# Down-projection scales fetched with the zeros by one gather, and a fourth bank for the gate/up scales

## The chip, the cores and the metric

One Trainium2 chip, eight cores. Every core runs the same program on its share of the tokens and needs nothing from the others. The metric is the device time of the slowest core in microseconds (us), median of several runs. Engines: PE (TensorE, matmul), DVE (VectorE), ACT (ScalarE), POOL (GpSimd), SP (SyncE, which issues transfers).

## The reference

`x` is (4, 256, 512) f32. The layer is a "macaron": half a quantised feed-forward block, attention, half the same feed-forward block again.

```python
x = x + 0.5 * ffn(layernorm(x)); x = x + attn(layernorm(x)); x = x + 0.5 * ffn(layernorm(x))
# ffn: GPTQ weights of 4 bits, w = sc[g_idx] * (wq - (zq[g_idx] + 1))
inter = einsum('bsh,hf->bsf', x, w_gu)              # w_gu (512, 2*1376), 4 groups of rows
h = silu(inter[..., :1376]) * inter[..., 1376:]
y = einsum('bsf,fh->bsh', h, w_d)                   # w_d (1376, 512), 10 groups; g_idx is an input
# attn: one key/value head, 32 query heads of 16, ALiBi slopes, causal softmax, projection Wo
```

Both weights are unpacked and scaled on the chip, once, during the first feed-forward block, and kept in SBUF for the second. Products keep f32 accuracy by splitting each operand into a rounded high part and a low part (three matmuls for one).

## The kernel before

Two cores share a batch row. Each core does the first feed-forward block for all 256 tokens of its row, then attention and the second block for its own 128. Each engine has one in-order instruction list, written by hand; semaphores (`wait_ge`, `then_inc`) tie the lists together. Nothing reorders them.

**Start.** `x`, the packed words and the constants are loaded. DVE takes mean and variance of `x` (L694), ACT gives the inverse root, DVE refines it (L708, L711) and writes the normalised `xn` (L751). PE transposes it, ACT and DVE split it (`xt`). Small tables are made beside this: one-hot group selectors, their transposes on PE (L1137 for the down selectors), the scales and the scaled zeros of gate/up as rows in `sz3_sp`, and the down scales' low part on POOL (L474).

**First feed-forward block, blocks j = 0 to 10 of 128 hidden columns.** Block j needs two "units" u = 2j, 2j+1 of gate/up weights. For a unit PE spreads the scales over the rows with a selector matmul (L1067), DVE multiplies by the unpacked nibbles (L774), ACT rounds to the high part (L556), DVE makes the low part (L781). PE then does 12 matmuls for gate and 12 for up (L1099), each ended by one that subtracts the zeros (L1112); ACT takes silu (L571), DVE multiplies (`h_mul`, L802), ACT and DVE split h into `hs` (`h_high` L577, `h_low` L807), which has two buffers. The weights of the down product for block j go this way: DVE unpacks (`d_unpack`, L786), POOL subtracts the zeros (`down_sub`, L450) which an indirect DMA has gathered by group from DRAM (L462), DVE scales (`d_scale`, L794) by scales that PE has spread into a PSUM bank (L1077), ACT makes the high part (L565), POOL the low part (`down_low`, L454). PE does `down(j)` (L1122, six matmuls) two blocks later, after gate and up of block j+2.

Two waits matter for what follows: `down(j)` waits for `d_lo >= j+1`, that is for `down_low(j)`; and `h_high(j)` waits for `down_ok >= j-1`, that is for `down(j-2)`, since it reuses that buffer of `hs`. In the program before, POOL's loop is `down_sub(j+1)`, `down_low(j)`, gather, and `down_sub(j+1)` waits for `h_lo >= j+1`, that is `h_low(j)`.

After block 10 come matmuls on an idle operand (L1131, x20) while DVE normalises again, then attention and the second block.

## Time and profile before

| | us |
|---|---|
| three runs: lowest, median, highest | 150.41, 150.66, 151.96 |
| the profiled execution: its time | 151.4 |
| the profiled execution: span of its slowest core (core 3) | 149.6 |
| spans of all cores | 148.2 to 149.6 |
| mean granted TensorE clock of cores 2, 3 and 7 (share of full) | 0.998, 1.000, 1.000 |
| the same of the other five | 0.988 to 0.989 |

The span runs from the first to the last instruction of a core; the time has 1.8 us around it. Busy shares are averages over stages with different limits, so a stage is read from its own waits: the chain of waits tells which work ended last at each moment, the timeline gives one engine's instructions in order, with the idle time before each and who ended it. Where two instructions of an engine overlap in the timeline, the engine starts the next before the last has drained; start to start is then what one costs.

### The profile page before, as it was taken

The numbers are of one execution on the slowest core, as the hardware profiler recorded it, in microseconds if no ns is written. First come the engines' busy times: TensorE is split into PE (matmuls) and PEld (weight loads), VectorE is DVE, ScalarE is ACT, GpSimd is POOL, SyncE is SP. The second block draws the span as 40 slices with busy tenths as digits, with TensorE's granted clock in tenths as the row PEclk, the third lists the DMA queues.
The fourth block names the chain that finished last, engine by engine and source line by source line (L and its number), as shares of the span: only waits on it lengthen the run. The fifth ranks groups of instructions, "written<-read, shape, count | busy, mean of one in ns | idle before, by whom it ended". The sixth has DMA issues, their size and how long they took to land.

```text
span 149.6 us, 2768 instructions; the slowest of 8 cores (148.2 to 149.6 us)
## 1 busy us (share of the span) xinstructions
PE 137.3 (92%) x1072; PEld 110.9 (74%) x1072; DVE 97.7 (65%) x198; ACT 61.8 (41%) x129; POOL 51.4 (34%) x60
## 2 busy tenths in 40 slices
PE   6989958769999999999999799999799899999992
PEld 2446947759999989999974778875456378889992
DVE  6899679999979999976548226896436560221312
ACT  4255354254455165524450725469956010221110
POOL 8131603997678668725872900000000000000000
PEclk9999999999999999999999999999999999999999
DMA  7649990257446335411729000000000000000002
GB/s 126 150 107 238 230 267 15 36 122 165 123 119 112 86 84 91 112 65 24 276 56 220 11 20 0 4 0 0 4 0 4 0 0 4 0 0 0 0 0 70
DMA packets 6471, 11.01 MB, mean 74 GB/s; under 512 B 1003, under 2 KB 2691, under 8 KB 6455
## 3 DMA queue, kind: packets, MB, share of 16 engines
q1 hardware_dynamic: 5315, 7.88, 20.4%
q0 software_dynamic: 864, 2.82, 9.9%
q8 instruction: 8, 0.13, 0.4%
q10 hardware_dynamic: 280, 0.14, 0.3%
q14 instruction: 4, 0.03, 0.1%
HBM read 10.33 MB, written 0.35 MB: 71 GB/s over the span
## 4 chain that ended last, share of the span: by engine, by line
PE 74%; DVE 11%; ACT 6%; DMA 4%; issue 3%; SPq 1%; DVEq 0%; ACTq 0%
PE bank L1099 15%; PE bank L1392 10%; PE bank L1122 9%; PE bank L1418 5%; DMA x<-x 4%; PE bank L1131 4%; PE bank L1067 3%; PE bank L1303 3%; ACT qp L631 3%; PE bank L1211 3%; PE bank L1312 2%; PE bank L1259 2%; PE bank L1286 2%; DVE w_gu L781 1%; PE bank L1077 1%
## 5 line engine op out<-in xcount | busy, mean ns | idle before, releaser
L1099 PE MATMUL bank<-xt,w_gu 128*128 128x256 f32 (+1 forms) x240 | 31.7, 283 | 0.8 <-ACT sil L571 0.8
L1099 PEld LDWEIGHTS bank<-xt,w_gu 128*128 128x128 f32 (+1 forms) x240 | 30.7, 188 | 1.4 <-ACT w_gu L556 0.9
L450 POOL TENSOR_TENSOR raw_d<-raw_d,zd 128x512 int32<-128x512 int32 (+1 forms) x11 | 14.7, 1337 | 17.7 <-issue 10.2
L1122 PE MATMUL bank<-w_d,hs 128*128 128x512 f32 (+1 forms) x66 | 16.7, 393 | 0.0
L1392 PE MATMUL bank<-w_gu,xt 128*128 128x512 f32 (+1 forms) x72 | 16.4, 377 | 0.2 <-ACT xt L665 0.2
L1131 PE MATMUL bank<-idle_b 128*128 128x512 bf16 x55 | 14.9, 423 | 1.3 <-POOL idle_b L429 1.3
L454 POOL TENSOR_TENSOR w_d<-wf,w_d 128x512 fp32r<-128x512 f32 (+1 forms) x11 | 14.3, 1299 | 1.8 <-ACT w_d L565 1.8
L1392 PEld LDWEIGHTS bank<-w_gu,xt 128*128 128x128 f32 x72 | 13.0, 188 | 2.4 <-ACT xt L665 0.5
L781 DVE TENSOR_TENSOR w_gu<-bank,w_gu 128x512 fp32r<-128x512 f32 (+1 forms) x22 | 13.9, 673 | 0.6
L774 DVE TENSOR_TENSOR bank<-raw,bank 128x512 f32<-128x512 uint8 (+1 forms) x22 | 14.0, 676 | 0.3 <-PE bank L1067 0.2
L565 ACT CAST w_d<-wf 128x512 fp32r<-128x512 f32 (+1 forms) x11 | 6.8, 621 | 17.4 <-DVE wf L794 17.4
L1122 PEld LDWEIGHTS bank<-w_d,hs 128*128 128x128 f32 (+1 forms) x66 | 11.8, 188 | 2.1
L462 POOL DMA_INDIRECT zd<-down_zero_rows,gdi x11 | 11.0, 1003 | 5.8 <-issue 5.1
L556 ACT CAST w_gu<-bank 128x512 fp32r<-128x512 f32 (+1 forms) x20 | 11.4, 576 | 2.0 <-DVE bank L774 1.8
L1131 PEld LDWEIGHTS bank<-idle_b 128*128 128x128 bf16 x55 | 5.6, 107 | 8.6 <-issue 2.9
L1067 PE MATMUL bank<-sz_sp,sel_gu 72*128 72x256 f32 (+2 forms) x44 | 9.0, 289 | 1.2 <-DVE w_gu L781 1.2
L1030 DVE SCALAR_TENSOR_TENSOR h<-bank,rstd,sil 128x512 f32<-128x512 f32 (+1 forms) x3 | 2.1, 695 | 11.1 <-PE bank L1400 8.1
L577 ACT CAST hs<-hf 128x256 fp32r<-128x256 f32 (+1 forms) x11 | 4.5, 406 | 11.8 <-PE bank L1122 9.4
L1067 PEld LDWEIGHTS bank<-sz_sp,sel_gu 72*128 72x128 f32 (+1 forms) x44 | 7.0, 188 | 3.0 <-DVE w_gu L781 2.2
L786 DVE TENSOR_SCALAR raw_d<-raw_d,cp 128x512 int32<-128x512 int32 (+1 forms) x11 | 8.6, 780 | 0.0
L1418 PE MATMUL bank<-w_d,ht 128*128 128x256 f32 (+1 forms) x66 | 8.3, 282 | 0.0
L946 DVE TENSOR_REDUCE nm<-bank 128x2 f32<-128x512 f32 (+1 forms) x12 | 7.5, 684 | 1.1 <-PE bank L1259 1.1
(161 smaller groups left out, 233.4 us busy)
## 6 DMA issues: line engine op xcount, KB each, us to landing
raw_d<-qw_d SPq DMA_DIRECT2D x10, 256.0 KB
w_at<-w_qkv SPq DMA_DIRECT2D x1, 1088.0 KB, 6.8
w_out<-w_o SPq DMA_DIRECT2D x4, 256.0 KB, 5.1
x<-x SPq DMA_DIRECT2D x2, 256.0 KB, 4.2
raw<-qw_gu SPq DMA_DIRECT2D x2, 256.0 KB
raw<-qw_gu SPq DMA_DIRECT2D x2, 240.0 KB
raw<-qw_gu SPq DMA_DIRECT2D x2, 128.0 KB, 4.9
mask_f<-masks SPq DMA_DIRECT2D x1, 256.0 KB, 8.5
```

What stands on the lines that cost most here:

```text
L450: nc.gpsimd.tensor_tensor(q, q, zd[0:jw(j), j % NR, :], ALU.subtract).then_inc(d_q, 1)
L454: nc.gpsimd.tensor_tensor(w_d[0:jw(j), j, 1, :], wf[0:jw(j), j % 2, :], w_d[0:jw(j), j, 0, :].bitcast(F32), ALU.subtract).then_inc(d_lo, 1)
L462: nc.gpsimd.indirect_dma_start(zd[0:jw(j), j % NR, :], None, z_rows_dram, row).then_inc(zd_in[j % NR], 16)
L556: nc.scalar.copy(weights(0, u), product(u)).then_inc(gu_hi, 1)
L774: nc.vector.tensor_tensor(w, q, w, ALU.mult).then_inc(gu_w, 1)
L781: nc.vector.tensor_tensor(weights(1, u), product(u), weights(0, u).bitcast(F32), ALU.subtract).then_inc(gu_lo, 1)
L1067: ins = nc.tensor.matmul(product(u)[:, k, :, :], sel[:, 2 * h + k, :], rows[:, :, cols(j)], start=True, stop=True)
L1099: nc.tensor.matmul(out, w_gu[:, j, a, k, g, 0:jw(j)], xt[:, b, k, :], start=(i == 0 and k == 0), stop=False)
L1122: ins = nc.tensor.matmul(acc[n][:, :], hs[0:jw(j), j % 2, a, n * P:(n + 1) * P], w_d[0:jw(j), j, b, :], start=(j == 0 and q == 0), stop=(j ...
L1131: nc.tensor.matmul(idle_bank[:, :], idle_b[:, 0:P], idle_b[:, :], start=True, stop=True)
L1392: nc.tensor.matmul(out[:, 0:n * P].rearrange("p (j n) -> p j n", n=P), xt[:, b, k, 0:P], w_gu[:, first:first + n, a, k, g, :], start=((a, ...
L1418: ins = nc.tensor.matmul(acc2[n][:, 0:D // 2], ht[0:jw(j), j, a, :], w_d[0:jw(j), j, b, half], start=(j == 0 and q == 0), stop=(j == NJ - ...
```

## The change

The down scales are copied, DRAM to DRAM, into the right half of a DRAM table whose left half gets the unpacked down zeros. The gather fetches a row of 1024 words, zeros and scales, into `zs`, and `d_scale` reads the scales from SBUF. The down selectors, their transposes and copies, the split of the down scales and the 11 PE spreads are gone. PSUM bank 3 becomes a fourth bank for the gate/up spreads. `x` is requested first; the small `bulk` table is requested by POOL; the masks are converted by ACT. The orders of POOL, DVE, ACT, PE and SP in the first block are rewritten around a constant LATE = 4.

```diff
+    LATE = 4
-            w = scale_ps[u % 3][:, :].rearrange("p (k g n) -> p k g n", k=KT // 2, g=2)
+            w = scale_ps[u % 4][:, :].rearrange("p (k g n) -> p k g n", k=KT // 2, g=2)
@@ sync
-            sp_.dma_start(bulk[:, :], t["bulk"]).then_inc(bulk_in, 16)
             for n in range(2):
                 sp_.dma_start(x[:, n, :], x_in[n * P:(n + 1) * P, :]).then_inc(x_in_s[n], 16)
             load_raw(0)
-            load_raw(1)
...
+            sp_.wait_ge(zd_ok, 1)
+            zeros = bass.AP(zs_dram.tensor, 0, [[2 * D, G_D], [D // 8, 8], [1, D // 8]])
+            sp_.dma_start(zeros, zdi[:, :]).then_inc(zd_out, 16)
+            load_raw(1)
@@ gpsimd
+            pool.dma_start(bulk[:, :], t["bulk"]).then_inc(bulk_in, 16)
             nc.gpsimd.memset(idle_b[:, :], 0.0).then_inc(idle_ok, 1)
...
             def down_sub(j):
                 pool.wait_ge(dw_ok, j + 1)
-                if j >= 1:
-
-                    pool.wait_ge(h_lo, j)
-                pool.wait_ge(zd_in[j % NR], 16 * (j // NR + 1))
+                if j <= LATE:
+                    pool.wait_ge(h_lo, j + 1)
+                if 1 <= j <= LATE:
+                    pool.wait_ge(d_w, j)
+                if j >= LATE + 2:
+                    pool.wait_ge(d_w, j)
+                pool.wait_ge(zs_in[j % NR], 16 * (j // NR + 1))
...
-            def gather_zeros(j):
+            def gather(j):
                 if j >= NR:
-                    pool.wait_ge(d_q, j - NR + 1)
+                    pool.wait_ge(d_w, j - NR + 1)
                 row = bass.IndirectOffsetOnAxis(ap=gdi[0:jw(j), j:j + 1], axis=0)
-                nc.gpsimd.indirect_dma_start(zd[0:jw(j), j % NR, :], None, z_rows_dram, row).then_inc(zd_in[j % NR], 16)
+                nc.gpsimd.indirect_dma_start(zs[0:jw(j), j % NR, :], None, zs_dram, row).then_inc(zs_in[j % NR], 16)
...
-            nc.gpsimd.tensor_tensor(sd_p[low, :], sd_raw[low, :], sd_p[low, :].bitcast(F32), ALU.subtract).then_inc(sd_ok, 1)
+            gather(0)
+            pool.wait_ge(gu_w, 1)
+            gather(1)
+            for j in range(LATE + 1):
+                down_sub(j)
+                gather(j + 2)
+                if j >= 1:
+                    down_low(j - 1)
+            down_sub(LATE + 1)
+            gather(LATE + 3)
+            down_sub(LATE + 2)
+            gather(LATE + 4)
+            down_low(LATE)
+            down_low(LATE + 1)
+            for j in range(LATE + 2, NJ):
                 if j + 1 < NJ:
                     down_sub(j + 1)
+                if j + 3 < NJ:
+                    gather(j + 3)
                 down_low(j)
@@ scalar
             for j in range(NJ):
-                if j >= 2:
-                    d_high(j - 1)
...
                 h_high(j)
+                if 1 <= j <= LATE + 1:
+                    d_high(j - 1)
+                if LATE < j < NJ - 1:
+                    d_high(j)
@@ vector
             def d_scale(j):
-                dve.wait_ge(d_s, j + 1)
...
-                                               in1=scale_d_ps[0:jw(j), :], op0=ALU.subtract, op1=ALU.mult).then_inc(d_w, 1)
+                                               in1=zs[0:jw(j), j % NR, D:2 * D].bitcast(F32), op0=ALU.subtract, op1=ALU.mult).then_inc(d_w, 1)
...
                 h_mul(j)
+                if 1 <= j <= LATE:
+                    d_unpack(j)
+                if LATE <= j < NJ - 1:
                     d_unpack(j + 1)
+                if 1 <= j <= LATE:
+                    d_scale(j - 1)
                 h_low(j)
+                if j == LATE + 1:
+                    d_scale(j - 1)
+                if LATE < j < NJ - 1:
+                    d_scale(j)
@@ tensor
-            def spread_down_scales(j):
...
             pe.wait_ge(xt_lo, 2)
+            group_sums()
             for half in range(2):
                 first_gate_up(0, 1, half)
-            spread_scales(3)
-            group_sums()
...
                 if j + 2 < NJ:
                     spread_scales(2 * j + 4)
+                    spread_scales(2 * j + 5)
                 if j >= 2:
                     down(j - 2)
```

POOL's order in the first blocks, before. `zd` are the gathered zeros, `w_d` the down weights' parts; a `raw_d` row is `down_sub(j)`, a `w_d` row `down_low(j)`; the second `raw_d` row below is `down_sub(1)`.

```order
L450 TENSOR_TENSOR raw_d<-raw_d,zd 128x512 [waits down_zeros_gathered0,down_nibbles_unpacked]
L462 DMA zd<-down_zero_rows,gdi 128x512 [waits down_zeros_subtracted]
L450 TENSOR_TENSOR raw_d<-raw_d,zd 128x512 [waits down_zeros_gathered1,h_lo_ready,down_nibbles_unpacked]
L454 TENSOR_TENSOR w_d<-wf,w_d 128x512 [waits down_weights_hi_ready]
L462 DMA zd<-down_zero_rows,gdi 128x512 [waits down_zeros_subtracted]
L450 TENSOR_TENSOR raw_d<-raw_d,zd 128x512 [waits down_zeros_gathered2,h_lo_ready,down_nibbles_unpacked]
```

The same place in the changed program:

```order
L448 TENSOR_TENSOR raw_d<-raw_d,zs 128x512 [waits down_zeros_and_scales_gathered0,h_lo_ready,down_nibbles_unpacked]
L460 DMA zs<-down_zero_and_scale_rows,gdi 128x1024
L448 TENSOR_TENSOR raw_d<-raw_d,zs 128x512 [waits down_weights_scaled,down_zeros_and_scales_gathered1,h_lo_ready,down_nibbles_unpacked]
L460 DMA zs<-down_zero_and_scale_rows,gdi 128x1024 [waits down_weights_scaled]
L452 TENSOR_TENSOR w_d<-wf,w_d 128x512 [waits down_weights_hi_ready]
L448 TENSOR_TENSOR raw_d<-raw_d,zs 128x512 [waits down_weights_scaled,down_zeros_and_scales_gathered2,h_lo_ready,down_nibbles_unpacked]
```

The gather has moved ahead of `down_low`, and `down_sub(j)` now waits for `h_low(j)`, one block later than before.

DVE's order around block 2 before (`wf` is `d_scale`, `hf` `h_mul`, `hs` `h_low`, `bank<-raw` a gate/up scaling, `w_gu` its low part):

```order
L764 TENSOR_SCALAR raw<-raw,cp 128x2x512
L794 SCALAR_TENSOR_TENSOR wf<-raw_d,bank 128x512
L774 TENSOR_TENSOR bank<-raw,bank 128x512 x2
L781 TENSOR_TENSOR w_gu<-bank,w_gu 128x512 x2
L802 TENSOR_TENSOR hf<-sil,bank 128x256
L786 TENSOR_SCALAR raw_d<-raw_d,cp 128x512
L807 TENSOR_TENSOR hs<-hf,hs 128x256
```

and in the changed program:

```order
L755 TENSOR_SCALAR raw<-raw,cp 128x2x512
L792 TENSOR_TENSOR hf<-sil,bank 128x256
L777 TENSOR_SCALAR raw_d<-raw_d,cp 128x512
L784 SCALAR_TENSOR_TENSOR wf<-raw_d,zs 128x512
L797 TENSOR_TENSOR hs<-hf,hs 128x256
L765 TENSOR_TENSOR bank<-raw,bank 128x512 x2
L772 TENSOR_TENSOR w_gu<-bank,w_gu 128x512 x2
```

`d_scale` has moved from the head of the block to just ahead of `h_low`, and its second operand from PSUM to SBUF.

## Rows read from the trace of the kernel before

**Rows 1.** The page, busy us (share of the span) xinstructions, slowest core.
```profile
PE 137.3 (92%) x1072; PEld 110.9 (74%) x1072; DVE 97.7 (65%) x198; ACT 61.8 (41%) x129; POOL 51.4 (34%) x60
```

**Rows 2.** Chain that ended last: start us, us, what.
```profile
1.63 5.53 DMA x<-x
...
44.83 1.43 PE bank L1099 x12
...
50.02 1.43 PE bank L1099 x12
...
55.42 1.44 PE bank L1099 x12
...
60.42 0.23 PE bank L1077
...
78.04 4.33 PE bank L1131 x20
```

**Rows 3.** Timeline, DVE, 0 to 36 us: start us, us, operation, [idle before <-releaser].
```profile
7.19 0.69 DVE L694 BATCH_NORM_STATS2 stats<-x 128x6 f32<-128x512 f32 x1 [0.60 <-DMA x<-x]
...
8.77 0.30 DVE L862 TENSOR_TENSOR onehot<-cp,gcl 128x144 fp32r<-128x144 f32 x1
...
9.36 1.17 DVE L711 SCALAR_TENSOR_TENSOR rstd<-nwt,rstd 128x2 f32<-128x2 f32 x1
10.57 1.41 DVE L751 TENSOR_SCALAR xn<-x,mv,rstd 128x512 f32<-128x512 f32 x2
...
16.72 0.70 DVE L774 TENSOR_TENSOR bank<-raw,bank 128x512 f32<-128x512 uint8 x1
...
27.09 2.95 DVE L786 TENSOR_SCALAR raw_d<-raw_d,cp 128x512 int32<-128x512 int32 x1
29.97 0.41 DVE L807 TENSOR_TENSOR hs<-hf,hs 128x256 fp32r<-128x256 f32 x1
30.30 0.80 DVE L764 TENSOR_SCALAR raw<-raw,cp 128x1024 int32<-128x1024 int32 x1
```

**Rows 4.** Timeline, POOL, 0 to 36 us, same columns.
```profile
9.24 1.27 POOL L474 TENSOR_TENSOR sd_p<-sd_raw,sd_p 10x512 fp32r<-10x512 f32 x1 [2.69 <-ACT sd_p L536]
...
26.23 0.96 POOL L462 DMA_INDIRECT zd<-down_zero_rows,gdi  x1 [0.27 <-POOL raw_d L450]
```

**Rows 5.** Timeline, DVE, 36 to 86 us, same columns.
```profile
39.70 0.43 DVE L807 TENSOR_TENSOR hs<-hf,hs 128x256 fp32r<-128x256 f32 x1 [0.18 <-ACT hs L577]
40.04 0.68 DVE L794 SCALAR_TENSOR_TENSOR wf<-raw_d,bank 128x512 f32<-128x512 int32 x1
...
43.52 0.65 DVE L786 TENSOR_SCALAR raw_d<-raw_d,cp 128x512 int32<-128x512 int32 x1
...
50.08 0.42 DVE L807 TENSOR_TENSOR hs<-hf,hs 128x256 fp32r<-128x256 f32 x1
...
81.23 0.16 DVE L711 SCALAR_TENSOR_TENSOR rstd<-nwt,rstd 128x2 f32<-128x2 f32 x1
```

**Rows 6.** Timeline, POOL, 36 to 86 us, same columns.
```profile
40.26 1.29 POOL L450 TENSOR_TENSOR raw_d<-raw_d,zd 128x512 int32<-128x512 int32 x1 [0.98 <-issue]
41.51 1.30 POOL L454 TENSOR_TENSOR w_d<-wf,w_d 128x512 fp32r<-128x512 f32 x1
```

**Rows 7.** Timeline, ACT, 36 to 86 us, same columns.
```profile
39.26 0.41 ACT L577 CAST hs<-hf 128x256 fp32r<-128x256 f32 x1 [1.08 <-PE bank L1122]
```

**Rows 8.** Timeline, PE, 36 to 92 us, same columns.
```profile
37.62 1.55 PE L1122 MATMUL bank<-w_d,hs 128*128 128x512 f32 x6
```

**Rows 9.** Core 0, windows: busy PE, PEld, DVE, ACT, POOL, PEclk, DMA, GB/s.
```profile
24.00:28.00 4.00, 2.53 (x18) 2.09 (x18) 4.00 (x7) 1.59 (x4) 3.47 (x3) 1.00 0.00 0
28.00:32.00 4.00, 4.00 (x23) 4.00 (x23) 4.00 (x6) 0.72 (x2) 3.82 (x4) 0.57 0.60 131
```

**Rows 10.** Core 0, timeline, PE, 20 to 37 us, columns as in rows 3.
```profile
29.01 2.76 PE L1099 MATMUL bank<-xt,w_gu 128*128 128x256 f32 x12
```

**Rows 11.** The gathered tile zd: DMA from issue to landing.
```profile
DMA to landing us min/median/max: 4.0/5.5/7.3
```

197 lines of the change are left out of this document (60 added, 137 removed).

## The prediction

> **What bounds the kernel now.** I read the page, then the chain of waits, then the timelines of DVE, POOL, ACT and PE one beside the other, and core 0 for the clock. PE is busy 92% of the span [rows 1], but that is an average. From about 34 to 78 us the chain is PE alone: gate of block 5 starts at 44.83 and gate of block 6 at 50.02, so a block costs 5.19 us of PE, and gate of block 7 to the idle matmuls takes 55.42 to 78.04, 22.62 us [rows 2]. Before 34 us the chain changes engine all the time: it waits for x (1.63 to 7.16 [rows 2]), then runs on DVE, and PE waits for what DVE and POOL deliver. What comes after the idle matmuls at 78.04 is untouched by the change. So I work out when those start; the rest follows unchanged. DVE has room in a block of the PE stretch: from `d_scale` at 40.04 to the next unpack at 43.52 it works 3.48 us, with unpack and `h_low` about 4.4 of 5.19 [rows 5].
>
> **Start, up to `xn`.** Now: x lands at 7.16, its statistics start at 7.19, small tables end with 8.77 + 0.30, and L711 starts at 9.36 and takes 1.17 us for 2 words a partition [rows 3]; the same instruction takes 0.16 us at 81.23 [rows 5]. Beside the slow one POOL runs L474, 9.24 to 10.51 [rows 4]: DVE waited for it. The Trainium skill, SBUF — State Buffer, section "Who interferes with whom", says that a DVE instruction with two SBUF inputs contends with a GpSimd instruction that reads SBUF; the trace agrees, by 1.17 against 0.16 us. The change deletes L474: -1.0 us. x is asked for about 0.47 us earlier, one DMA issue ahead: with the same 5.53 us it lands at 6.7: -0.5. The zeros' unpacking (0.4 us between 8.37 and 8.77) moves ahead of the statistics and takes the place of the down one-hots: -0.4. The sum is -1.9 to -2.0: `xn` starts at 8.6, not at 10.57 [rows 3]. This needs `bulk` by 4.7 us. It is now fetched from POOL's queue. No row shows a direct transfer from there; the gathers, from the same queue, land 4.0 to 7.3 us after issue [rows 11], so bulk is there between 4.7 and 8.0. I take the low end, since the queues are empty then, and keep 8.0 for a rival.
>
> **From `xn` to `h_low(1)`.** In the trace the third gate/up scaling starts 6.15 us after `xn` (16.72) [rows 3]. Its order is kept, so 14.75. The group sums now stand ahead of 16 of the 24 first matmuls, so their result is there before DVE asks. DVE's list is then: scaling 0.65, sums 0.4, scaling 0.7, two low parts 1.3, unpack 0.45, `h_mul` 0.35, ACT's high part 0.45, `h_low(0)` 0.35: 19.4. Next two scalings and two low parts 2.6, the large unpack 0.7 to 0.8 [rows 3], `h_mul` 0.35, unpack 0.45, `d_scale(0)` 0.65: `h_low(1)` starts at 24.3. Before it started at 29.97, after an unpack that stood 2.95 us from 27.09 [rows 3] behind POOL. So far -5.7 us. The new `d_scale` reads two SBUF operands and would suffer as L711 did, but it stands right behind an unpack or `h_low`, and the next `down_sub` waits for it, so POOL reads nothing then: cost nothing, and up to 1.3 us each [rows 6] if that cover went. Moving the masks to ACT costs nothing: ACT is 41% busy [rows 1].
>
> **Blocks 2 to 5: a closed loop.** `down_low(j-1)` now stands behind `down_sub(j)` and a gather, and `down_sub(j)` waits for `h_low(j)`. `down(j-1)` waits for `down_low(j-1)`, `h_high(j+1)` for `down(j-1)`, `h_low(j+1)` for `h_high(j+1)`. So one turn per block, each link from a row: `h_low` starts at 39.70 and POOL's subtract at 40.26, 0.56 [rows 5, 6]; subtract 1.29 [rows 6]; gap 0.27 and gather 0.96 [rows 4]; low part 1.30 [rows 6]; six matmuls 1.55 and 0.05 to start [rows 8]; ACT starts at 39.26, 0.09 after those end at 39.17, and `h_low` 0.44 later [rows 7]. Sum 6.5 us a turn. Before, `down_low(j)` itself followed `h_low(j)`, so the loop had two blocks and PE's 5.19 was longer. Four turns bring `h_low(5)` to 24.3 + 26.0 = 50.3; before it was at 50.08 [rows 5]. The whole lead of 5.7 us is spent. PE stands still about 3.3 us ahead of `down(0)` and 1.5 us in each turn. If a gather of twice the bytes keeps POOL longer, each turn grows: no gain is possible, and by the row of 0.96 I set nothing, with up to 0.35 us a turn for the end of the range.
>
> **After block 5.** `down_low(4)` is put behind `d_scale(4)`, a gather, a subtract, `d_scale(5)` and another gather: from the start of `h_low(5)` 1.1 + 0.96 + 1.29 + 0.27 + 0.96 + 1.30 = 5.9, then `down(4)` 1.4: gate of block 7 starts at 50.3 + 7.4 = 57.7. Before, at 55.42 [rows 2]: 2.3 late. From there PE is the chain again: `down_low(j)` ends some 3.9 us after `d_scale(j)`, before PE asks for it, and unpacks that wait for POOL leave DVE at 5.1 us a block, which two spare microseconds cover. Four spreads of down scales go, at 0.23 to 0.33 [rows 2]: -1.0. End of the stretch at 57.7 + 21.6 = 79.3 against 78.04: +1.3 us. All 11 spreads would have been 2.6 us in a stretch that PE bounds.
>
> **The clock.** On core 0 PE was busy 2.53 of 4 us from 24 to 28, and the granted clock of the next 4 us is 0.57 of full, that is the 1.2 GHz level for most of them [rows 9]; 12 matmuls took 2.76 us there [rows 10], against 1.6 at full. Gate and up of that block took 1.45 us more, unseen since PE had to wait anyway. Four other cores show the same dip. The new standstills are 3.3 us ahead of `down(0)`, 1.5 a turn, and 2.8 ahead of `down(4)`. What falls within the turns is mostly absorbed by PE's waiting; after the last nothing absorbs it: +1.45.
>
> **Sum.** Against the profiled execution (span 149.6, time 151.4): -5.7 + 5.9 + 2.1 - 1.0 = +1.3, +1.45 for the clock, span 152.4, time 154.2. The median of the runs is 0.74 below the profiled time, so 150.66 + 2.75 = **153.4 us**.
>
> **The rivals.** (1) The loop without a dip of the clock, as core 3 had none before: 150.66 + 1.3 = 152.0. For it: two or three cores are spared now; against: the slowest of eight counts and the standstills are longer. 0.24. (2) Bulk late: DVE does the tables of bulk and zeros ahead of the statistics of x, about 1.3 us; bulk at 8.0 puts `xn` at about 11.9, 3.3 us later: 156.7. It decides from bulk at 4.7 us on. 0.12. (3) The other side, faster: the loop does not close, because POOL gets `down_low` done by the time PE asks. Then PE would run from `down(0)` at 28.7 without a stop: 1.4, six blocks of 4.97, 4.5 and 4.4 for the last two and 2.8 is 71.5, that is 144.2. Half of the loop's price would do for 148. Against it stands every link above; for it, that I may have overlooked how far POOL runs ahead, or that the lead at `h_low(1)` is larger. It decides from a turn below about 5.7 us on. 0.15. (4) The change doesn't do what it says: the gather of 1024 words costs POOL so much or lands so late (7.3 us for half the bytes [rows 11], against some 9 us from issue to use) that `down_sub` waits for data: one more microsecond a turn, 157 and more. 0.05. The forecast has the remaining 0.44.
>
> **How the numbers follow.** About 1% (1.5 us) is what these runs can tell from no change. Slower by over 1%, above 152.2: the forecast, (2), (4): 0.61 less a little for forecasts that come out just under, 0.59. Within 1%: most of (1), 0.26. Faster: (3), 0.15. The range 149.4 to 157.2 leaves out most of (3) and the worst of (4). Within the forecast's own case, a turn of 6.3 to 6.8 and a start-up off by 0.5 give 151.8 to 155.
>
> **What would show it.** `xn` at 8.6 and L711's successor under 0.3 us (start-up right). `h_low(1)` to `h_low(5)` 6.5 us apart each, and PE idle ahead of every `down(0)` to `down(4)`, released by POOL's low part (loop right). A granted clock below 0.9 behind those. The spreads of down scales missing from the PE stretch, 4.97 us a block from block 7 on. The prediction is wrong if the distance is near 5 us, or if DVE waits for bulk or for a gathered tile.

## The result: 7.6% slower

| | before | changed |
|---|---|---|
| median of the runs, us | 151.31 (150.41 to 154.20, 4 runs) | 162.99 (161.56 to 165.01, 4 runs) |
| profiled execution, time and span of the slowest core | 151.4, 149.6 | 162.43, 160.6 |

The ratio is 1.076, with an interval of 1.062 to 1.090. The forecast was 153.4 with a range up to 157.2: the direction was right, and the loss of 11.7 us is more than four times the 2.75 forecast. In some executions of every kernel here the cores of a die show a lower granted clock than the others and the time is some per cent longer (here 154.20 and 165.01); the ratios and intervals leave these out, and without them the two medians are 150.66 and 162.43.

The page of the changed kernel, slowest core (core 0): the busy shares, the clock in 40 slices, the chain by engine, and two groups with their idle time and its releaser.

```profile
PE 138.5 (86%) x1053; PEld 112.0 (70%) x1053; DVE 101.4 (63%) x194; ACT 60.3 (38%) x127; POOL 49.7 (31%) x59
...
PEclk9999987969999999699999999999999999999999
...
PE 47%; POOL 12%; DVE 11%; DMA 9%; ACT 8%; issue 7%; SPq 3%; DVEq 0%; POOLq 0%; ACTq 0%
...
L1094 PE MATMUL bank<-w_d,hs 128*128 128x512 f32 (+1 forms) x66 | 19.2, 431 | 11.3 <-POOL w_d L452 10.1
...
L564 ACT CAST hs<-hf 128x256 fp32r<-128x256 f32 (+1 forms) x11 | 4.5, 405 | 31.0 <-PE bank L1094 25.0
```

PE was 92% busy [rows 1] and now is 86%, on fewer matmuls. The chain names POOL with 12%. `down` (L1094) waits 10.1 us for POOL's low part, five times, and ACT's `h_high` (L564) waits for `down`: the two ends of the loop that the prediction drew.

The chain of core 0, start, us and what (answers to [rows 2]):

```profile
1.31 4.58 DMA bulk<-bulk
...
8.73 0.59 SPq L357
...
12.16 9.90 DMA raw_d<-qw_d
...
89.02 4.33 PE bank L1103 x20
```

SP asks for `raw_d(0)`, the packed down weights of block 0, at 12.16 and it is there at 22.06: that is the longest piece before block 1. The row of 8.73 is the request for `raw(1)`. Then DVE's timeline (columns as in [rows 3], answers to [rows 3, 5]): `xn`, the unpack that waited for `raw_d(0)`, `h_low` of blocks 1, 2 and 5, and the last block.

```profile
9.84 1.41 DVE L742 TENSOR_SCALAR xn<-x,mv,rstd 128x512 f32<-128x512 f32 x2
...
22.08 0.49 DVE L777 TENSOR_SCALAR raw_d<-raw_d,cp 128x512 int32<-128x512 int32 x1 [2.87 <-DMA raw_d<-qw_d]
...
28.56 0.42 DVE L797 TENSOR_TENSOR hs<-hf,hs 128x256 fp32r<-128x256 f32 x1
...
36.34 0.43 DVE L797 TENSOR_TENSOR hs<-hf,hs 128x256 fp32r<-128x256 f32 x1 [2.66 <-ACT hs L564]
...
56.39 0.42 DVE L797 TENSOR_TENSOR hs<-hf,hs 128x256 fp32r<-128x256 f32 x1 [0.78 <-ACT hs L564]
...
83.26 1.76 DVE L784 SCALAR_TENSOR_TENSOR wf<-raw_d,zs 96x512 f32<-96x512 int32 x1 [1.46 <-POOL raw_d L448]
...
86.01 1.28 DVE L797 TENSOR_TENSOR hs<-hf,hs 96x256 fp32r<-96x256 f32 x1 [0.66 <-ACT hs L564]
```

POOL in the first turn (answers to [rows 4, 6]): subtract, gather of 1024 words, low part.

```profile
29.11 1.28 POOL L448 TENSOR_TENSOR raw_d<-raw_d,zs 128x512 int32<-128x512 int32 x1 [2.80 <-DVE hs L797]
30.55 0.95 POOL L460 DMA_INDIRECT zs<-down_zero_and_scale_rows,gdi  x1 [0.15 <-issue]
31.52 1.27 POOL L452 TENSOR_TENSOR w_d<-wf,w_d 128x512 fp32r<-128x512 f32 x1
```

PE (answers to [rows 8, 10]): `down(0)` to `down(4)`, gate of block 7, the idle matmuls.

```profile
32.94 2.88 PE L1094 MATMUL bank<-w_d,hs 128*128 128x512 f32 x6 [2.72 <-POOL w_d L452]
40.74 1.61 PE L1094 MATMUL bank<-w_d,hs 128*128 128x512 f32 x6 [1.04 <-POOL w_d L452]
47.70 1.61 PE L1094 MATMUL bank<-w_d,hs 128*128 128x512 f32 x6 [1.77 <-POOL w_d L452]
54.24 1.63 PE L1094 MATMUL bank<-w_d,hs 128*128 128x512 f32 x6 [1.35 <-POOL w_d L452]
62.70 2.06 PE L1094 MATMUL bank<-w_d,hs 128*128 128x512 f32 x6 [3.25 <-POOL w_d L452]
...
64.55 2.73 PE L1070 MATMUL bank<-xt,w_gu 128*128 128x256 f32 x12
...
88.86 4.49 PE L1103 MATMUL bank<-idle_b 128*128 128x512 bf16 x20
```

Read one below the other, these are the loop: `h_low(1)` at 28.56, subtract, gather, low part, `down(0)` at 32.94, which takes 2.88 us at a granted clock of 0.50 (33.0 to 35.6 us, that is 1.2 GHz; PE had stood for 2.72 us) and not 1.61, `h_high(2)`, `h_low(2)` at 36.34. The same view of the kernel before, on its slowest core:

```profile
77.88 4.49 PE L1131 MATMUL bank<-idle_b 128*128 128x512 bf16 x20
```

The stretch ends 11.0 us later, as the spans are 11.0 apart, and that is the loss. Core 0 is the worst case of the start: over the eight cores DVE waits 0 to 2.87 us for `raw_d(0)`. The mean start of the idle matmuls over the eight cores is 77.3 us before and 87.7 in the change; it is used below as a second measure beside the time.

### The profile page after: what moved, and what is told of

Its sections match the earlier page's. It is cut to its first block, busy times and chain, and to the rows that moved or that the text cites. A ratio compares the mean times of both kernels' runs of the same rounds, so it can differ in the third digit from the quotient of the medians.

```text
span 160.6 us, 2721 instructions; the slowest of 8 cores (157.3 to 160.6 us)
## 1 busy us (share of the span) xinstructions
PE 138.5 (86%) x1053; PEld 112.0 (70%) x1053; DVE 101.4 (63%) x194; ACT 60.3 (38%) x127; POOL 49.7 (31%) x59
## 4 chain that ended last, share of the span: by engine, by line
PE 47%; POOL 12%; DVE 11%; DMA 9%; ACT 8%; issue 7%; SPq 3%; DVEq 0%; POOLq 0%; ACTq 0%
PE bank L1341 10%; PE bank L1094 8%; DMA raw_d<-qw_d 6%; PE bank L1367 5%; POOL raw_d L448 5%; POOL w_d L452 4%; POOL zs L460 3%; PE bank L1252 3%; DMA bulk<-bulk 3%; DVE wf L784 3%; PE bank L1103 3%; PE bank L1070 2%; ACT qp L622 2%; PE bank L1160 2%; PE bank L1261 2%
## 5 line engine op out<-in xcount | busy, mean ns | idle before, releaser
L1070 PE MATMUL bank<-xt,w_gu 128*128 128x256 f32 (+1 forms) x240 | 34.4, 298 | 2.6 <-DVE hf L792 2.3
L1070 PEld LDWEIGHTS bank<-xt,w_gu 128*128 128x128 f32 (+1 forms) x240 | 33.4, 204 | 3.9 <-DVE hf L792 2.5
L1094 PE MATMUL bank<-w_d,hs 128*128 128x512 f32 (+1 forms) x66 | 19.2, 431 | 11.3 <-POOL w_d L452 10.1
L448 POOL TENSOR_TENSOR raw_d<-raw_d,zs 128x512 int32<-128x512 int32 (+1 forms) x11 | 14.6, 1329 | 30.7 <-DVE hs L797 22.4
L1094 PEld LDWEIGHTS bank<-w_d,hs 128*128 128x128 f32 (+1 forms) x66 | 12.5, 202 | 15.0 <-issue 12.9
L564 ACT CAST hs<-hf 128x256 fp32r<-128x256 f32 (+1 forms) x11 | 4.5, 405 | 31.0 <-PE bank L1094 25.0
L777 DVE TENSOR_SCALAR raw_d<-raw_d,cp 128x512 int32<-128x512 int32 (+1 forms) x11 | 13.1, 1197 | 3.5 <-DMA raw_d<-qw_d 3.5
L460 POOL DMA_INDIRECT zs<-down_zero_and_scale_rows,gdi x11 | 10.7, 973 | 8.0 <-issue 4.6
L797 DVE TENSOR_TENSOR hs<-hf,hs 128x256 fp32r<-128x256 f32 (+1 forms) x11 | 5.5, 501 | 9.5 <-ACT hs L564 9.5
L784 DVE SCALAR_TENSOR_TENSOR wf<-raw_d,zs 128x512 f32<-128x512 int32 (+1 forms) x11 | 8.5, 779 | 1.5 <-POOL raw_d L448 1.5
```

The lines of the kernel that those rows point to most:

```text
L448: nc.gpsimd.tensor_tensor(q, q, zs[0:jw(j), j % NR, 0:D], ALU.subtract).then_inc(d_q, 1)
L460: nc.gpsimd.indirect_dma_start(zs[0:jw(j), j % NR, :], None, zs_dram, row).then_inc(zs_in[j % NR], 16)
L777: nc.vector.tensor_scalar(words, words, cp[0:jw(j), C_SHD:C_SHD + 1], 15, ALU.logical_shift_right, ALU.bitwise_and).then_inc(dw_ok, 1)
L784: nc.vector.scalar_tensor_tensor(out=wf[0:jw(j), j % 2, :], in0=raw_d[0:jw(j), j % NR, :], scalar=1.0, in1=zs[0:jw(j), j % NR, D:2 * D].bi ...
L1070: nc.tensor.matmul(out, w_gu[:, j, a, k, g, 0:jw(j)], xt[:, b, k, :], start=(i == 0 and k == 0), stop=False)
L1094: ins = nc.tensor.matmul(acc[n][:, :], hs[0:jw(j), j % 2, a, n * P:(n + 1) * P], w_d[0:jw(j), j, b, :], start=(j == 0 and q == 0), stop=(j ...
```

## The experiments

### 1. One piece at a time, on the changed kernel

**low_first: `down_low` ahead of `down_sub`.**

```diff
             for j in range(LATE + 1):
+                if j >= 1:
+                    down_low(j - 1)
                 down_sub(j)
                 gather(j + 2)
-                if j >= 1:
-                    down_low(j - 1)
```

At the switch of orders `down_low(4)` likewise moves ahead of `down_sub(6)`. The expectation words two things wrongly: `down_sub` subtracts the zeros, and `down_sub(j)` waits for `h_low(j)`, not for that of the next block.

> The changed kernel with one order turned round: on POOL and DVE the spread of the low down numbers of block j-1 (down_low) now stands ahead of the high minus low subtraction of block j (down_sub) and of its gather, instead of behind both. Theory of the closed loop: in the changed kernel down(j-1) waits for down_low(j-1), which stands behind down_sub(j), which needs h_low(j+1), which needs h_high(j+1) and so the end of down(j-1) before it; four such turns of 6.5 to 7.8 us are read from the trace of the change. With the order turned, down_low(j-1) needs nothing of block j, so the turns fall to what PE has to do in a block, about 5.0 us; the matmul groups end some 12 to 15 us earlier and the run takes 148 to 151 us. Rival, shared port and engines: DVE or POOL is the bound at 5.5 to 6 us a block, and the run takes 153 to 158 us. If the loop is not the cause, about 163 us as the change.

Measured: 153.78 us, ratio 1.018 (1.010 to 1.026). Turning the calls round gives back about 9 of the 11.7 us, and the idle matmuls start at 79.2 in the mean, 8.5 us earlier. So the loop over POOL is the main cause. The run is slower than my own forecast of 148 to 151, and the trace says why. PE on the slowest core (core 7), `down(0)`, `down(1)`, `down(3)` and `down(4)`:

```profile
30.22 1.62 PE L1094 MATMUL bank<-w_d,hs 128*128 128x512 f32 x6 [0.69 <-POOL w_d L452]
35.26 1.55 PE L1094 MATMUL bank<-w_d,hs 128*128 128x512 f32 x6
...
46.34 1.62 PE L1094 MATMUL bank<-w_d,hs 128*128 128x512 f32 x6 [0.98 <-POOL w_d L452]
53.97 1.69 PE L1094 MATMUL bank<-w_d,hs 128*128 128x512 f32 x6 [2.44 <-POOL w_d L452]
```

`down(0)` to `down(2)` (40.23) are 5.0 us apart, PE's own pace. Then two more waits come up, at the switch of orders (2.44), and behind DVE, which on core 0 waits 1.06 us for a load of `raw_d` at 41.10.

**rawd_early: `load_raw_d(0)` right behind `load_raw(0)` on SP.**

> The changed kernel with the load of the down scales and zeros of block 0 (raw_d(0)) asked for right behind raw(0) on SP, and not behind the spread rows and the selected zeros. In the trace of the change it is issued at 12.16 and landed at 22.05, and DVE waits 2.87 us for it with up(1) and h_low(1) behind. Theory that this wait is what set h_low(1) back by 3 us: the wait is gone, h_low(1) starts near 25.5 and the run takes 159.5 to 160.5 us. Rival: the queues are full in this stretch, so another load (raw(1), the spread scales) comes late in its place, and the run is within 1 us of the change.

(`raw_d(0)` holds packed down weights, not scales and zeros.)

Measured: 161.38 us, ratio 1.065 (1.056 to 1.074). On core 0 the wait of 2.87 is gone, `h_low(1)` starts at 26.18 and the idle matmuls at 86.49, 2.4 us earlier; in the mean of the cores they start at 86.6, 1.1 earlier. The medians are 1.6 us apart, below the 2.5 to 3.5 expected, and the intervals overlap. So the traces show the wait and that it goes; what it is worth in time is near the noise.

**bulk_sp: `bulk` asked for first on SP, not by POOL.**

> The changed kernel with the bulk constants asked for first on SP's queue and not by POOL. In the trace of the change POOL's bulk is issued at 1.31 and landed at 5.89, xn starts at 9.84, and raw_d(0) is issued by SP at 12.16 and landed at 22.05, with DVE waiting 2.87 us for it. Theory that the late start of the SP list and of xn costs what it shows: bulk lands near 3.6, xn starts near 8.9, and the whole is 1 us shorter, or up to 3 us if SP's list then runs earlier too, so 160 to 162 us. Rival: x is what xn waits for, and one more item ahead of it on SP delays it by some 0.6 us: the run takes 163 to 164 us.

Measured: 162.21 us, ratio 1.073 (1.065 to 1.081); 0.8 us less than the change, which the intervals do not tell apart from nothing. DVE on core 0:

```profile
6.95 0.36 DVE L835 TENSOR_SCALAR zdb<-zdw,cp 80x8 int32<-80x8 int32 x2 [1.76 <-DMA zdw<-qz_d]
...
10.07 1.40 DVE L742 TENSOR_SCALAR xn<-x,mv,rstd 128x512 f32<-128x512 f32 x2
```

`bulk` was not the only thing waited for: next in DVE's list stands the unpacking of the down zeros, and it waits 1.76 us for `zdw`. `xn` starts no earlier. The change had moved that unpacking ahead of the statistics of `x`, so either load holds them up.

**warm: 14 matmuls on idle data in PE's wait ahead of `down(0)` and of `down(4)`.**

> The changed kernel with 14 matmuls of 256 columns on idle data ahead of down(0) and of down(4), in the time in which PE stands and waits for POOL's down_low; they write an unused half of the gate's bank. Theory that the half clock behind a standstill is a term of its own: down(0) took 2.88 us and gate(7) 2.73 us in the change; both come down to their rows at full clock and the run is 2.5 to 3.5 us shorter, 159.5 to 160.5 us. Rival: the loop over POOL sets the turns, so that what PE loses in a dip is taken out of its next wait, and at most the dip behind the last standstill counts: 0 to 1.5 us shorter, 161.5 to 163 us.

Measured: 160.99 us, ratio 1.064 (1.054 to 1.075), 2.0 us less, with intervals that overlap; the idle matmuls start at 85.0 in the mean, 2.7 earlier. PE and then DVE on core 0:

```profile
31.29 1.70 PE L1145 MATMUL bank<-idle_b 128*128 128x256 bf16 x14 [0.75 <-ACT sil L558]
33.11 1.60 PE L1094 MATMUL bank<-w_d,hs 128*128 128x512 f32 x6
```

```profile
28.71 0.42 DVE L797 TENSOR_TENSOR hs<-hf,hs 128x256 fp32r<-128x256 f32 x1
35.24 0.43 DVE L797 TENSOR_TENSOR hs<-hf,hs 128x256 fp32r<-128x256 f32 x1 [1.38 <-ACT hs L564]
```

`down(0)` takes 1.60 and not 2.88, at a granted clock of 1.00 (33 to 35 us), and the first turn 6.53 and not 7.78. The rival, that a dip inside the loop is absorbed, falls: `down` is a link of the loop. The result lies between the two forecasts, as only the parts of the dips that stand in the loop or behind it would count.

### 2. The block orders of before, with everything else of the change

**old_order** takes the block loops of DVE, ACT and POOL from the kernel before: `down_sub(j+1)`, `down_low(j)`, `gather(j+3)`; `down_sub(j)` waits for `h_lo >= j`; `d_scale(j-1)` at the head of block j. **old_order_apart** adds a wait:

```diff
                 if j >= 1:
                     pool.wait_ge(h_lo, j)
+                if j >= 2:
+                    pool.wait_ge(d_w, j - 1)
```

**old_order_rawd** is old_order with `load_raw_d(0)` early.

> The changed kernel (x first, one gather for zeros and scales, no down selectors or spreads, fourth bank) with the block orders of DVE, ACT and POOL put back as in the kernel before: down_sub(j+1) ahead of down_low(j) and the gather behind both, down_sub(j) waits for h_low(j-1) alone, d_scale(j-1) at the head of block j. Theory that the new order, and not the gathered scales, cost the time: no closed loop, PE bounds the stretch at 4.97 us a block in place of 5.19, and the run takes 147.5 to 149.5 us. Rival, the operand from SBUF: d_scale now stands beside down_sub with two SBUF operands, and takes about 1.76 us as d_scale(10) did in the change, not 0.68; DVE then needs 5.4 us or more a block and the run takes 152 to 155 us.

> As the kernel with the old orders, with one wait more on POOL: down_sub(j) also waits for d_scale(j-2), so that d_scale, which reads two SBUF operands, never runs beside a subtract of POOL. If the collision has a price, this is faster than the old order alone by 0.5 to 1 us a block at most, 2 to 5 us in all. Rival: the collision costs no more than it does for any DVE instruction beside POOL, or PE covers it; then both are within 0.7 us, or this one is slower by up to 1 us for the later subtract.

> As the kernel with the old orders, with raw_d(0) asked for right behind raw(0) on SP. In the changed kernel with the new orders this gave 1.6 us, and DVE's wait for it of 2.87 us went. If the start is still what bounds here, it gives 1 to 2.5 us again: 146 to 148 us. With the old orders d_unpack(0) stands in block 1 and not in block 0, so the rival is that the transfer has landed by then anyway: within 0.5 us of the old order alone.

Measured: 159.46 (ratio 1.058, 1.050 to 1.066), 158.66 (1.051, 1.042 to 1.060) and 155.41 us (1.029, 1.022 to 1.037). Both theories on the first were too fast. Without the closed loop, but with the old orders, the kernel still loses 8 us, so the prices of the parts do not add up: each set of orders meets other waits. DVE on core 1 of old_order:

```profile
28.85 0.49 DVE L762 TENSOR_SCALAR raw_d<-raw_d,cp 128x512 int32<-128x512 int32 x1 [4.90 <-DMA raw_d<-qw_d]
29.58 1.66 DVE L769 SCALAR_TENSOR_TENSOR wf<-raw_d,zs 128x512 f32<-128x512 int32 x1
```

The first block pays for a load: `raw_d(1)` is waited for 4.90 us. Asking for `raw_d(0)` early takes 4 us away, where 1 to 2.5 were expected. The added wait changed nothing that can be measured (each median lies in the other's interval), and the reason is in its trace: `d_scale` still takes 1.67, 2.06, 1.78 and 1.76 us four times on core 1, as often as without the wait. The wait was set one block too far back: what starts beside `d_scale(j-1)` is `down_sub(j)`, and that now waits for `d_scale(j-2)`, long done. So this run says nothing on the price of the collision.

### 3. SP's list

SP now asks for `raw(1)` at 8.73 and for `raw_d(0)` at 12.16, behind the zeros and the spread rows. Before, `raw(1)` stood directly behind `raw(0)` and `raw_d(0)` went out at 9.22, the first of the three here:

```profile
9.22 1.89 SPq L370 DMA_DIRECT2D raw_d<-qw_d  x3
```

Share of the transfer engines on core 1, last columns PEclk, DMA, GB/s; first two lines before, last two changed:

```profile
0.00:8.00 8.00, 6.51 (x27) 3.33 (x28) 5.91 (x19) 2.66 (x5) 3.85 (x16) 1.00 0.69 141
8.00:12.00 4.00, 3.09 (x18) 1.48 (x16) 3.89 (x14) 2.04 (x6) 1.26 (x1) 1.00 0.57 124
```

```profile
0.00:8.00 8.00, 5.70 (x16) 2.29 (x17) 4.87 (x18) 2.56 (x5) 3.97 (x16) 1.00 0.43 103
8.00:12.00 4.00, 4.00 (x21) 2.03 (x20) 3.63 (x12) 0.30 (x2) 0.00 (x0) 1.00 0.39 98
```

The transfer engines are busy less than half the time until 12 us, and from 20 to 24 us, when the data is needed, all the time (1.03 against 0.77); before they were so from 12 to 20 us (1.04 and 1.08). Three runs put `raw(1)` and `raw_d(0)` behind `raw(0)`; **old_sp_narrow** also halves the gathers: it leaves the down scales and their copy out and multiplies by the zeros in their place, so its output is another.

```diff
             load_raw(0)
+            load_raw(1)
+            load_raw_d(0)
             sp_.wait_ge(sz_zero, 2)
```

> The changed kernel with SP's list alone edited: raw(1) and raw_d(0) are asked for right behind raw(0), as raw(1) was in the kernel before, instead of at about 9 and 12 us. In the change the transfer engines are 0.43 busy up to 8 us and 0.39 from 8 to 12 us, and 1.03 from 20 to 24 us, where the loads are waited for; before they were 0.69, 0.57 and 0.77. Theory that the loads come late because SP asks late: DVE waits for no load up to h_low(1), which starts near 25, and with the loop of POOL left as it is the run takes 159 to 160.5 us. Rival: the loads only trade places and delay x and bulk: within 1 us of the change.

> The changed kernel with the block orders of before and with SP's list as in the run above. With the old orders alone DVE waited 4.90 us for raw_d(1) on core 1 and POOL 2.52 us for a gather. Theory that the late loads, and not the orders, made that kernel slow: the waits shrink and the run takes 149 to 152 us. Rival: three gathers of 512 KB ahead of raw_d(1) and raw_d(2), twice the bytes of before, keep them late whatever SP does with raw(1) and raw_d(0): 154 us or more.

> The kernel with the block orders of before and SP's early list (153.9 us), with gathers of 512 words and not of 1024, and without the copy of the down scales: d_scale multiplies by the zeros in their place, still from SBUF (the down scales are left out, so the output is another). In the sister POOL waited 8.43, 2.52 and 1.54 us for gathers. Theory that twice the bytes make them late: those waits fall to under 1 us behind the first, and the run takes 150 to 152 us. Rival: the gathers wait for their issue and not for bytes, and d_scale beside POOL (1.76, 2.06, 1.79 us against 0.68) is what costs: within 1 us of 153.9.

Measured: after_sp 160.37 us (1.061, 1.052 to 1.071), 2.6 less than the change; old_sp 153.88 (1.018, 1.006 to 1.031), 5.6 less than old_order; old_sp_narrow 152.73 (1.016, 1.008 to 1.023). So the late loads cost 5.6 us in the old orders, where DVE waits for `raw_d(1)` as well, and 2 to 2.6 us in the new ones: there the intervals of the two ratios still overlap, while the idle matmuls start at 85.5 in the mean and not at 87.7. Twice the bytes in the gathers cost 1.1 us between the medians, which the intervals don't part from nothing. POOL's longest wait behind the first block in old_sp, core 0:

```profile
36.23 1.29 POOL L444 TENSOR_TENSOR raw_d<-raw_d,zs 128x512 int32<-128x512 int32 x1 [2.44 <-DMA zs<-down_zero_and_scale_rows,gdi]
```

With 512 words it is not there, but the time hardly moves, so it is mostly covered.

What still keeps these two runs behind the kernel before can be read from DVE. DVE of old_sp_narrow, core 0, `h_low(1)` to `h_low(2)`, then PE's gate of block 3, then `h_low(2)` of the kernel before:

```profile
26.59 1.28 DVE L780 TENSOR_TENSOR hs<-hf,hs 128x256 fp32r<-128x256 f32 x1 [0.60 <-ACT hs L547]
...
28.52 2.07 DVE L767 SCALAR_TENSOR_TENSOR wf<-raw_d,zs 128x512 f32<-128x512 int32 x1
```

```profile
32.84 2.65 PE L1052 MATMUL bank<-xt,w_gu 128*128 128x256 f32 x12 [3.49 <-ACT sil L541]
```

```profile
35.05 0.41 DVE L807 TENSOR_TENSOR hs<-hf,hs 128x256 fp32r<-128x256 f32 x1
```

From `h_low(1)` to `h_low(2)` it takes 7.35 us (to 33.94), before 5.08 (29.97 [rows 3] to 35.05). Of the 2.3 between, `h_low(1)` has 0.9 (1.28 and not 0.41, beside POOL's low part) and `d_scale(1)` 1.4 (2.07 and not 0.67, beside POOL's subtract). PE then stands 3.49 us, its gate of block 3 takes 2.65 us at a granted clock of 0.57 where 1.60 is usual, and `h_low(3)` comes 6.12 us after `h_low(2)`, not 4.65. So in the old orders these collisions over SBUF, and the standstill behind them, account for about 3.7 us over these two blocks. That is read from one core; no run takes them away alone, and the share of the scales' operand is not isolated.

### 4. Keeping the good order to the end

**low_smooth**: low_first with `d_scale(4)` ahead of `h_low(5)`, `down_low(4)` ahead of the gather, `d_unpack(5)` behind `h_low(4)`, `raw_d(0)` early. **low_sp**: the same with SP's list of part 3. **late7_sp**: the same with `LATE = 7`.

> The kernel with down_low ahead of down_sub (153.8 us) with three places mended that its trace shows: PE waited 2.44 us ahead of down(4) for POOL's down_low(4), which stood behind d_scale(4) and a gather (now d_scale(4) ahead of h_low(5), down_low(4) ahead of the gather); d_unpack(5) stood in block 4 and waited 1.06 us for the transfer of raw_d(5) (now behind h_low(4)); raw_d(0) is asked for early. If these are the stalls that are left, 148.5 to 150.5 us. Rival: the three slots of raw_d set the turns (a slot is asked for after d_scale and lands 6 us later), and what is mended in one place is waited for in the next: 151.5 to 153 us.

> The kernel with down_low first and the three mended places (spans 146.7 to 148.0 us on its undisturbed cores), and SP's list as in the runs above. Theory of the late loads: the start gains another 0.5 to 1.5 us: 147.5 to 149.5 us, faster than the kernel before. Rival: raw_d(0) was the only load waited for and it was early already: 149.5 to 150.5 us.

> As the last, with LATE = 7: the order in which down_low(j-1) stands ahead of down_sub(j), and d_scale(j-1) ahead of h_low(j), is kept up to block 7 (the masks stay converted at block 4). In its sister with LATE = 4 the blocks up to 4 are 4.97 us apart, but from h_low(4) to h_low(7) it takes 18.8 us in place of 14.9: two d_unpack waits for raw_d, a d_scale of 2.45 us beside POOL, PE waiting 1.09 and 0.96 us. Theory that the switch to the other order costs that: 2 to 3 us less, 145 to 147.5 us. Rival: the blocks behind the switch are only moved, and at blocks 8 to 10 the switch costs the same, or the tail is longer: within 1 us of the sister.

Measured: low_smooth has one execution that can be compared, 150.16 us, so there is no interval; in its profile the four cores with a granted clock of 0.998 or above have spans of 146.7 to 148.0. low_sp 150.88 us, ratio 1.001 (0.996 to 1.006), level with the kernel before and slower than its theory and its rival. late7_sp 157.01 (1.039, 1.027 to 1.051): the theory fell, though its first half held. There `h_low` of blocks 3 to 7 are 4.97 us apart, up to 55.04 (60.71 before), and then PE stands 5.94 us ahead of the last `down` products at 76.17, behind this subtract of POOL (core 7):

```profile
73.55 1.26 POOL L448 TENSOR_TENSOR raw_d<-raw_d,zs 96x512 int32<-96x512 int32 x1 [5.85 <-DMA zs<-down_zero_and_scale_rows,gdi]
```

The last gather comes late. **reg_sp** then does without a switch: `down_low(j-1)`, `down_sub(j)`, `gather(j+2)` throughout. **reg_nowait** is its sister in which `down_sub` waits neither for `h_low(j)` nor for `d_scale(j-1)`.

> The changed kernel with one regular order for all blocks and no switch: POOL does down_low(j-1), down_sub(j), gather(j+2) up to block 9 and down_sub(10), down_low(9), down_low(10) at the end; DVE does d_unpack(j), d_scale(j-1), h_low(j), and in block 10 d_unpack(10), d_scale(9), d_scale(10) ahead of h_mul(10); SP's list asks early. In the kernel with LATE = 7 the h_low of blocks 3 to 7 are 4.97 us apart and h_low(7) starts at 55.04 on its slowest core, against 60.71 before; there the switch then lost all of it, with 5.94 us of PE waiting ahead of the last down products, 5.85 of it the gather of block 10, asked for late. Theory that the pace of 4.97 can be kept to the end: the idle matmuls start at 71.5 to 73 in place of 77.88, and the run takes 145 to 147.5 us, faster than the kernel before. Rival: in block 10 the subtract, two scalings and two low parts stand one behind the other (about 7 us) and PE waits for them: 148 to 151 us.

> As the last, but down_sub waits for its own inputs alone, not for h_low(j) and d_scale(j-1). Then a subtract of POOL falls beside d_scale and the other DVE work on SBUF. Theory that DVE with two SBUF operands beside POOL is slow (2.45 and 1.76 us against 0.68 in the traces so far): d_scale or h_low take 1.3 to 2.4 us in most blocks, a block takes DVE over 5 us and the run is 2 to 6 us slower than its sister. Rival: what the collision costs is covered, since PE bounds the block: within 1 us, or faster because the subtracts come earlier.

Measured: 156.61 us (1.041, 1.035 to 1.047) for reg_sp; reg_nowait has two executions that can be compared, 154.86 and 156.74, and no interval. In reg_sp, core 0, `h_low(9)` starts at 64.63 against 70.86 before, so over 6 us are in hand. POOL, and SP in the same stretch:

```profile
63.40 0.96 POOL L458 DMA_INDIRECT zs<-down_zero_and_scale_rows,gdi  x1
...
71.55 1.26 POOL L446 TENSOR_TENSOR raw_d<-raw_d,zs 96x512 int32<-96x512 int32 x1 [3.81 <-DMA zs<-down_zero_and_scale_rows,gdi]
```

```profile
61.66 0.58 SPq L402 DMA_DIRECT2D w_at<-w_qkv  x1
```

The 1088 KB of the attention's weights went out just ahead of the last gather, because the stretch is quicker and `w_at` waits only for the gate/up scalings. The gather takes 8 us from issue; DVE waits 1.93 us for `raw_d(10)` and PE 5.67 ahead of the last `down` products, and all of the lead is gone. reg_nowait was inconclusive on what it was made for: `d_scale` takes 0.68 us in all blocks but the last, with or without the wait, as POOL's subtract falls at another time anyway.

### 5. The last load, and the kernel that beats both

**reg_wat**: reg_sp with `w_at` behind `raw_d(10)` and the last gather. **reg_gather**: reg_wat with the gather first in each block and `down_sub(9)` ahead of `down_low(8)`; in block 10 DVE also does `h_mul(10)` ahead of `d_scale(10)`, ACT `silu(10)` ahead of `d_high(9)`, and `down_sub(9)` no longer waits for `h_low(9)` and `d_scale(8)`. **reg_raw3**: reg_gather with `raw(3)` behind `raw_d(2)`. POOL's part of reg_gather against reg_wat:

```diff
-            for j in range(NJ - 1):
-                if j >= 1:
-                    down_low(j - 1)
-                down_sub(j)
-                if j + 2 < NJ:
-                    gather(j + 2)
-            down_sub(NJ - 1)
+            down_sub(0)
+            gather(2)
+            for j in range(1, NJ - 2):
+                gather(j + 2)
+                down_low(j - 1)
+                down_sub(j)
+            down_sub(NJ - 2)
+            down_low(NJ - 3)
+            down_sub(NJ - 1)
             down_low(NJ - 2)
             down_low(NJ - 1)
```

> The kernel with the regular order in all blocks (156.6 us), with one load of SP moved: w_at (1088 KB, for the attention) is asked for when raw_d(10) and the gather of block 10 have landed, and not at 61.66 us. In the sister the h_low of blocks 2 to 9 keep a pace of 4.9, h_low(9) starts at 64.63 (70.86 before), and then DVE waits 1.93 us for raw_d(10) and POOL 3.81 us for the gather of block 10, issued at 63.40 and landed at 71.5, with PE idle 5.67 us ahead of the last down products. Theory that the large transfer ahead of them in the queues makes both late: the gather lands 5 us after issue, d_scale(10) starts near 69.5, the idle matmuls near 74 to 75.5, and the run takes 147.5 to 149.5 us, faster than the kernel before. Rival: the gather is late by itself (its issue at 63.40 and twice the bytes) and block 10 stays a serial chain of about 7 us: 151 to 154 us; or w_at now comes late for the attention.

> The kernel with the regular order and the late w_at (152.5 us), with the gather moved ahead in each block (gather(j+2), down_low(j-1), down_sub(j)), into the 1.3 us in which POOL waits for ACT's high part, and with another last block: POOL does down_sub(9) ahead of down_low(8), DVE does h_mul(10) between d_scale(9) and d_scale(10), ACT silu(10) ahead of d_high(9). In the sister, on core 4, gather(10) is issued at 63.80, down_sub(9) at 66.84, down_low(10) at 72.65; PE idles 2.64 us ahead of down(9), and down(10) starts at 74.30. Theory that this chain of block 10 is what is left: gather(10) is issued near 60, down_sub(9) starts near 64, down(10) starts near 72 and the run is 1.5 to 3 us shorter, 149 to 151 us, faster than the kernel before by about 1%. Rival: d_scale(9) and d_scale(10), with two SBUF operands, now run beside POOL at 1.7 us each and above, as d_scale(10) did in the sister with 1.73 us, and the gain is under 1 us.

> The last kernel with raw(3), the words of the last gate and up blocks, asked for behind raw_d(2), at about 14 us as in the kernel before, and not at 27 us behind the wait for a slot of raw_d. In the sister DVE waits for raw(3) 1.91 us on core 2 ahead of a 1.67 us unpack (38.07), and h_low(4) comes 7.9 us after h_low(3) where the other blocks keep 4.9; the sister without the moved gather had no such wait. Theory that this one load costs the difference: the wait goes, h_low(3) to h_low(4) takes 5 us, and the run is 2 to 2.5 us shorter than its sister's fast runs (about 152.9), 150 to 151 us. Rival: raw_d(3) or a gather comes late in its place: within 1 us of the sister.

Measured: reg_wat 152.47 us, ratio 1.005 (1.001 to 1.009), against 1.041 for reg_sp (4.1 us between the medians): `w_at` was what made the gather late. What was left is the rival, the serial chain: PE stands 2.64 us ahead of `down(9)` on core 4. reg_gather gave 1.010 (1.002 to 1.017), 153.0 us, no gain; DVE on core 2:

```profile
38.07 1.67 DVE L749 TENSOR_SCALAR raw<-raw,cp 128x960 int32<-128x960 int32 x1 [1.91 <-DMA raw<-qw_gu]
```

and in reg_raw3 the same instruction:

```profile
36.98 0.77 DVE L749 TENSOR_SCALAR raw<-raw,cp 128x960 int32<-128x960 int32 x1
```

reg_raw3 has 150.21 us, ratio 0.9947 (0.9913 to 0.9981): half a per cent faster than the kernel before, with the gathered scales and without the 11 spreads. That is a small difference, and the interval overlaps that of low_sp (0.996 to 1.006). `h_low(3)` to `h_low(4)` is 4.97 us again, and in the profiled execution, the fastest of all, the idle matmuls start at 75.41 on core 2, 2.5 before those of the kernel before, and every core's granted clock is 0.998 or above. The time gains less: the median core's span is 1.3 us shorter than before over the executions compared, the slowest core's 0.65, and the slowest core has a clock of 0.987 to 0.989 in 7 of the 12 (before in 14 of 16). The chain of block 10 still holds PE 1.63 and, at 73.96, 0.92 us:

```profile
71.42 1.62 PE L1084 MATMUL bank<-w_d,hs 128*128 128x512 f32 x6 [1.63 <-POOL w_d L452]
```

## Why the prediction was right or wrong

On core 0 the forecast for the idle matmuls was 79.3, with the clock 80.75; in the chain they start at 89.02 (78.04 before [rows 2]). The 8.3 us between are the miss in the span (160.6 against 152.4). By the steps of the sum:

| step | forecast | measured | miss, us |
|---|---|---|---|
| `xn` starts | 8.6 | 9.84 | 1.2 |
| from `xn` to `h_low(1)` | 15.7 | 18.7 | 3.0 |
| four turns | 26.0 | 27.8 | 1.8 |
| from `h_low(5)` to gate of block 7 | 7.4 | 8.2 | 0.8 |
| from there to the idle matmuls | 21.6 + 1.45 | 24.5 | 1.4 |

- **The start.** Right: the one SBUF-to-SBUF step beside POOL goes from 1.17 to 0.16 us when L474 goes. Wrong: that `bulk` at 4.7 us was the only gate. It landed at 5.89, inside the bounds I had given, and I took the low end. The tables then came first, and the statistics of both halves of `x` started at 7.22; before, the first half was taken at 5.90, in the wait for the second. bulk_sp shows that `zdw` was a second gate, which the prediction did not name: a step moved ahead of the statistics brings its own load's wait along.
- **From `xn` to `h_low(1)`. This is the step that failed.** I moved DVE's and PE's lists and left SP's uncosted: `raw_d(0)` was taken to be there. The diff shows `load_raw(1)` moved down, and with it each load behind it. It landed at 22.06 and DVE waited 2.87 us (0 to 2.55 on the other cores, 1.4 in the mean). `h_low(0)` to `h_low(1)` takes 5.2 us, against 4.9 worked out. rawd_early and after_sp show this term. It is the largest single one; the rest of the miss is spread over the four others, so no one term would have brought 163 into the range.
- **The loop.** Right, link by link: turns of 7.78, 6.54, 6.96 and 6.55 us against 6.5, and low_first shows that it costs about 9 us. That this equals the distance between the forecast and rival (3), 9.2 us, is chance: the measured turns are longer than forecast, and with the loop open other waits took their place. A gather of twice the words costs POOL 0.95 us, as before. The first turn is long by the clock, the third by a subtract of 1.71 us that started beside DVE's `unpack_words(3)`, a collision that the sum had not priced.
- **The clock.** The dip behind the last standstill cost 1.1 us (gate of block 7 in 2.73 us, at a granted clock of 0.52 from 64.6 to 67.2 us, against 1.60 at 1.00), near the 1.45. Mis-sized was the sentence that a dip within the turns is mostly absorbed: `down(0)` took 2.88 us in place of 1.61, and since it is a link, the turn took it whole. warm shows it.
- **After block 5.** The two-operand `d_scale` was set to nothing, with a price of up to 1.3 us should the cover go. It went in block 10: 1.76 us beside POOL's low part, and `h_low(10)` 1.28. That, with the wait of 1.14 us ahead of the last `down`, is the last row of the table.
- **The rivals.** (2) came true in part (`bulk` between the ends). (3) could not come true at 144.2: with the loop open the run takes 153.8, since loads, the switch of orders and block 10 are each the next bound. (4) did not happen on POOL; the gathers land late only in the runs in which more stands in the queues. The range left out 163 because the misses of five terms all had one sign.

## What to carry to other kernels

Write down each engine's list as a loop that runs through the others, and look for the one item that stands ahead of what the next engine waits for: one call on POOL, placed behind two others, was worth 9 us here. When a diff reorders a queue of transfers, cost each load it passes by its own landing time, as you do an instruction; a load that nobody waited for becomes a gate as soon as the stretch gets quicker or the list longer. And when a bound is lifted, the next one is close: it took the loads, the switch, the attention's weights and one more load until a gain showed. It was 0.7 us, where the 11 spreads had been put at 2.6, and no run tells how much of it is theirs, since the fourth bank, the start and all the orders changed with them.
